# One tile of every fourth group gathered row by row: 96 rows by the sync engine, 32 by ScalarE's queue, 51 instead of 52 indirect gathers a round

**Profiler page.** One profiled execution on the slowest core, in us unless ns is written; L12 is line 12 of the kernel. 1 busy time (PEld: TensorE's weight loads), 2 busy tenths in 40 slices (PEclk: granted clock), 3 DMA queues, 4 the chain that ended last, 5 costly groups with the idle time before them and its releaser, 6 DMA issues.

```text
span 2564.3 us, 40356 instructions
## 1 busy us (share of the span) xinstructions
PE 2181.9 (85%) x12399; PEld 2057.9 (80%) x12400; DVE 1429.4 (56%) x2368; ACT 633.5 (25%) x1460; POOL 1598.0 (62%) x1667
## 2 busy tenths in 40 slices
PE   1789985558888888999999999999999999999998
PEld 1677773348888888888888888888888888888888
DVE  2699996724444444555555555555555555555554
ACT  0622225412222222222222222222222222222221
POOL 1000005477777777777777777777777777777773
PEclk7799996655555555555555555555555555555555
DMA  7699990122222222222222222222222222222221
GB/s 156 211 337 339 334 343 17 35 54 53 53 53 53 53 55 54 58 57 57 57 57 57 57 57 57 57 57 57 57 57 57 57 57 57 57 57 57 57 57 29
DMA packets 129467, 226.75 MB, mean 88 GB/s; under 512 B 62006, under 2 KB 87771, under 8 KB 129435
## 3 DMA queue, kind: packets, MB, share of 16 engines
q0 software_dynamic: 51584, 105.75, 16.2%
q1 hardware_dynamic: 77851, 120.60, 14.7%
HBM read 219.83 MB, written 6.40 MB: 88 GB/s over the span
## 4 chain that ended last, share of the span: by engine, by line
POOL 52%; issue 23%; PE 12%; DMA 5%; ACT 3%; DVE 2%; SPq 1%; ACTq 0%; DVEq 0%; POOLq 0%
POOL rows L510 52%; PE pB L565 7%; DMA rows<-h_table,srcs 3%; DMA X<-in_x_dram 2%; PE pA L684 1%; PE pD L733 1%; PE pA L575 1%; ACT onehot L828 1%; ACT onehot L857 1%; ACT onehot L817 1%; ACT rows L943 0%; PE pD L589 0%; PE pC L583 0%; PE pA L574 0%; SPq L365 0%
## 5 line engine op out<-in xcount | busy, mean ns | idle before, releaser
L510 POOL DMA_INDIRECT rows<-h_table,srcs x1612 | 1524.2, 946 | 516.0 <-issue 516.0
L733 PEld LDWEIGHTS pD<-work,rows 128*128 128x128 f32 x3224 | 748.2, 334 | 6.6 <-DVE work L1328 1.3
L733 PE MATMUL pD<-work,rows 128*128 128x56 f32 x3224 | 731.3, 402 | 1.1 <-DVE work L1328 1.1
L684 PE MATMUL pA<-ident,rows 128*128 128x128 f32 x1612 | 462.9, 431 | 219.0 <-DMA rows<-h_table,srcs 215.4
L988 ACT ACTIVATE work<-pA 128x512 f32<-128x512 f32 x496 | 256.3, 517 | 1571.7 <-PE pA L684 1564.2
L684 PEld LDWEIGHTS pA<-ident,rows 128*128 128x128 f32 x1612 | 316.0, 239 | 254.9 <-issue 213.6
L707 PE MATMUL pB<-QK,work 128*128 x1612 | 358.7, 418 | 0.7 <-ACT work L988 0.7
L707 PE MATMUL pC<-QK,work 128*128 x1612 | 356.7, 420 | 0.7 <-ACT work L988 0.7
L707 PEld LDWEIGHTS pB<-QK,work 128*128 128x128 f32 x1612 | 354.1, 333 | 1.1 <-issue 1.1
L707 PEld LDWEIGHTS pC<-QK,work 128*128 128x128 f32 x1612 | 351.3, 333 | 1.1 <-issue 1.1
L480 POOL TENSOR_TENSOR work<-sums_norms,rows 128x625 f32<-128x625 f32 x10 | 14.9, 1489 | 405.1 <-ACT rows L911 404.8
(11 more groups left out here) (152 smaller groups left out, 1670.0 us busy)
## 6 DMA issues: line engine op xcount, KB each, us to landing
rows<-in_edge_attr_dram SPq DMA_DIRECT2D x124, 832.0 KB, 6.5
rows<-h_table,srcs POOLq DMA_INDIRECT x1612
X<-in_x_dram SPq DMA_DIRECT2D x1, 3125.0 KB
h_table<-rows SPq DMA_DIRECT2D x10, 312.5 KB
work<-h_table SPq DMA_DIRECT2D x25, 125.0 KB
out_dram<-work SPq DMA_DIRECT2D x25, 125.0 KB
srcs<-in_src_dram SPq DMA_DIRECT2D x124, 6.5 KB, 1.7
QK<-in_dst_dram SPq DMA_DIRECT2D x1, 799.5 KB, 12.6
```

The lines of the kernel that those rows point to most:

```text
L510: pool.indirect_dma_start(out=rows[:, slot, j, :], out_offset=None, in_=h_table, in_offset=bass.IndirectOffsetOnAxis(ap=srcs[:, slot, j:j ...
L684: mm = pe.transpose(pA[:, 0, a * P:(a + 1) * P], rows[:, rows_slot, j, :], ident[:, :])
L733: mm = pe.matmul(agg_ps, rows[:, rows_slot, j, :], probs[:, j, :], start=(j == 0), stop=(j == J - 1))
```

**Timings so far.**

| what | value |
| --- | --- |
| profiled execution | 2566.28 us, span 2564.3 us |
| GpSimd (POOL) busy | 1598.0 us, 62% |
| TensorE (PE) busy | 2181.9 us, 85% |
| ScalarE (ACT) busy | 633.5 us, 25% |
| chain that ended last | POOL 52%, issue 23%, PE 12%, DMA 5% |
| indirect gathers | 1612, 946 ns each by mean |
| source loads, issue to landing | 124, 1.7 us by median |

**Reference program.**

```python
h = relu(layernorm(x))
q, k, v = h @ Wq.T, h @ Wk.T, h @ Wv.T
scores = sum(q[dst] * k[src], axis=1) / sqrt(d)
exp = exp(clip(scores - segment_max(scores, dst)[dst], -50, 50))
alpha = exp / (segment_sum(exp, dst)[dst] + 1e-9)
agg = segment_sum(v[src] * alpha[:, None], dst)
x = x + relu(agg @ Wp.T + bp + h)
```

**Change tried.** In slot 3 of each round, tile 12 is not gathered by GpSimd. Its 128 rows go to a buffer of their own, with two halves for alternate rounds, by 128 transfers of one row (512 bytes), whose address is a register loaded from the row's index. The sync engine issues 96 of them, 24 behind each of its four source loads; ScalarE's queue issues 32, as 8, 12 and 12, one round ahead. In round 0 the sync engine issues all 128. The indices are loaded into one partition by a strided transfer. The result's stores and the loads of `h` stand behind the second quarter of sync's rows, with a pair index one lower; the wait for the stored table stands ahead of the first source loads. Loops take two rounds a pass.

```diff
+ROW_SLOT = 3
+ROW_TILE = 12
+SP_ROWS = 96
+SP_LOADS = 12
+ACT_PARTS = (0, 8, 12, 12)
...
+        lone = spare3[:, 2 * PN + 2 * PAIR * D:]
+        lone_rows = lone[:, 0:2 * D].rearrange("p (s d) -> p s d", d=D)
+        lone_srcs = lone[0:1, 2 * D:4 * D].bitcast(I32).rearrange("p (s d) -> p s d", d=D)
+        act_srcs = lone[0:1, 4 * D:4 * D + 2 * (P - SP_ROWS)].bitcast(I32).rearrange("p (s d) -> p s d", d=P - SP_ROWS)
...
-        GATHER = 16 * J
+        GATHER = [16 * (J - 1 if i == ROW_SLOT else J) for i in range(RING)]
+        LONE_GATHER = 16 * P
+        assert ROUNDS % 2 == 1
...
-            def source_round(k):
+            def load_lone_sources(source, half):
+                with nc.allow_non_contiguous_dma(reason="one index of each partition, for the row addresses"):
+                    sp.dma_start(lone_srcs[:, half], source[:, ROW_TILE:ROW_TILE + 1].rearrange("p o -> o p")) \
+                        .then_inc(lone_srcs_loaded[half], 16)
+
+            def gather_lone_rows(half, quarter, rows):
+                for first in range(quarter * rows // RING, (quarter + 1) * rows // RING, SP_LOADS):
+                    count = min(SP_LOADS, (quarter + 1) * rows // RING - first)
+                    _, nodes = nc.values_load_multi_w_load_instructions(
+                        lone_srcs[0:1, half, first:first + count], engines=(mybir.EngineType.SP,), min_val=0, max_val=N - 1,
+                        skip_runtime_bounds_check_because="node indices of the graph, as for the indirect gathers")
+                    for p, node in enumerate(nodes):
+                        sp.dma_start(lone_rows[first + p:first + p + 1, half, :], h_table[bass.ds(node, 1), :]) \
+                            .then_inc(lone_gathered[half], 16)
+
+            def load_round(k, half, rounds, last=False, rows=SP_ROWS, pair=None):
+                sp.wait_ge(lone_srcs_loaded[half], (rounds + 1) * 16)
                 for i in range(RING):
-                    load_sources(group_sources(k * RING + i), i, [(gathered[i], k * GATHER)])
-
-            for g in range(RING):
-                load_sources(group_sources(g), g, [])
-            with sp.Fori(1, OUT_START) as k:
-                source_round(k)
+                    source = last_sources if last and i == RING - 1 else group_sources(k * RING + i)
+                    load_sources(source, i, [(gathered[i], k * GATHER[i])])
+                    if i == 0:
+                        wait_if(sp, agg_ready, (k - 1) * RING)
+                        sp.sem_inc(lone_turn, 1)
+                    gather_lone_rows(half, i, rows)
+                    if i == 1 and pair is not None:
+                        store_y(pair, pair)
+                        load_h(pair + 1, pair + 1)
+
+            last_sources = src[LAST:E].rearrange("(p j) -> p j", j=J)
+            load_lone_sources(group_sources(ROW_SLOT), 0)
+            load_lone_sources(group_sources(RING + ROW_SLOT), 1)
             sp.wait_ge(h2_stored, 16 * CHUNKS)
             load_h(0, 0)
-            source_round(OUT_START)
-            with sp.Fori(OUT_START + 1, ROUNDS - 1) as k:
-                source_round(k)
-                store_y(k - (OUT_START + 1), k - (OUT_START + 1))
-                load_h(k - OUT_START, k - OUT_START)
-            for g in range(G - RING, G - 1):
-                load_sources(group_sources(g), g % RING, [(gathered[g % RING], g // RING * GATHER)])
-            last_sources = src[LAST:E].rearrange("(p j) -> p j", j=J)
-            load_sources(last_sources, (G - 1) % RING, [(gathered[(G - 1) % RING], (G // RING - 1) * GATHER)])
-            for pair in range(LOOP_PAIRS - 2, PAIRS - 1):
+            load_round(0, 0, 0, rows=P)
+            EARLY = OUT_START // 2
+            with sp.Fori(0, EARLY) as h:
+                load_lone_sources(group_sources(h * 2 * RING + (2 * RING + ROW_SLOT)), 0)
+                load_round(h * 2 + 1, 1, h)
+                load_lone_sources(group_sources(h * 2 * RING + (3 * RING + ROW_SLOT)), 1)
+                load_round(h * 2 + 2, 0, h + 1)
+            h = EARLY
+            load_lone_sources(group_sources(h * 2 * RING + (2 * RING + ROW_SLOT)), 0)
+            load_round(h * 2 + 1, 1, h)
+            load_lone_sources(group_sources(h * 2 * RING + (3 * RING + ROW_SLOT)), 1)
+            load_round(h * 2 + 2, 0, h + 1)
+            with sp.Fori(EARLY + 1, (ROUNDS - 3) // 2) as h:
+                load_lone_sources(group_sources(h * 2 * RING + (2 * RING + ROW_SLOT)), 0)
+                load_round(h * 2 + 1, 1, h, pair=h * 2 - (2 * EARLY + 2))
+                load_lone_sources(group_sources(h * 2 * RING + (3 * RING + ROW_SLOT)), 1)
+                load_round(h * 2 + 2, 0, h + 1, pair=h * 2 - (2 * EARLY + 1))
+            load_lone_sources(last_sources, 0)
+            load_round(ROUNDS - 2, 1, ROUNDS // 2 - 1, pair=ROUNDS - 4 - OUT_START)
+            load_round(ROUNDS - 1, 0, ROUNDS // 2, last=True, pair=ROUNDS - 3 - OUT_START)
+            for pair in range(ROUNDS - 2 - OUT_START, PAIRS - 1):
                 store_y(pair, pair)
                 load_h(pair + 1, pair + 1)
             store_y(PAIRS - 1, PAIRS - 1)
...
                 for j in range(J):
+                    if slot == ROW_SLOT and j == ROW_TILE:
+                        continue
...
+            def row_tile(rows_slot, half, j):
+                if rows_slot == ROW_SLOT and j == ROW_TILE:
+                    return lone_rows[:, half, :]
+                return rows[:, rows_slot, j, :]
+
+            def turn_rows(rows_slot, times, m, turns, half=0, lone_times=0):
 
                 if turns[0] == 0:
-                    pe.wait_ge(gathered[rows_slot], gathers)
+                    pe.wait_ge(gathered[rows_slot], times * GATHER[rows_slot])
                 for q in turns:
-
+                    if rows_slot == ROW_SLOT and ROW_TILE in TURNS[q]:
+                        pe.wait_ge(lone_gathered[half], lone_times * LONE_GATHER)
                     wait_if(pe, rowsT_ready, m * 4 + q)
                     for a, j in enumerate(TURNS[q]):
-                        mm = pe.transpose(pA[:, 0, a * P:(a + 1) * P], rows[:, rows_slot, j, :], ident[:, :])
+                        mm = pe.transpose(pA[:, 0, a * P:(a + 1) * P], row_tile(rows_slot, half, j), ident[:, :])
                     mm.then_inc(rows_turned, 1)
...
+            def load_act_sources(source, half):
+                with nc.allow_non_contiguous_dma(reason="one index of a partition, for the row addresses"):
+                    act.dma_start(act_srcs[:, half], source[SP_ROWS:P, ROW_TILE:ROW_TILE + 1].rearrange("p o -> o p")) \
+                        .then_inc(act_srcs_loaded[half], 16)
+
+            def gather_act_rows(half, i, k):
+                first = sum(ACT_PARTS[:i])
+                if i == 1:
+                    act.wait_ge(agg_ready, k * RING)
+                    act.sem_inc(act_lone_turn, 1)
+                _, nodes = nc.values_load_multi_w_load_instructions(
+                    act_srcs[0:1, half, first:first + ACT_PARTS[i]], engines=(mybir.EngineType.Activation,),
+                    min_val=0, max_val=N - 1,
+                    skip_runtime_bounds_check_because="node indices of the graph, as for the indirect gathers")
+                for p, node in enumerate(nodes):
+                    p += SP_ROWS + first
+                    act.dma_start(lone_rows[p:p + 1, half, :], h_table[bass.ds(node, 1), :]) \
+                        .then_inc(lone_gathered[half], 16)
+
+            def ring_round(k, half, rounds, ahead=True, last=False, pair=None):
+                if ahead:
+                    act.wait_ge(act_srcs_loaded[1 - half], rounds * 16)
+                    act.sem_inc(act_lone_turn, 1)
                 for i in range(RING):
                     g = k * RING + i
                     if not (last and i == RING - 1):
@@ -1018,16 +1104,33 @@
                     exps(i % 2, g, 2)
                     if i == 1 and pair is not None:
                         copy_out_sums(pair, pair, k * RING)
-
+                    if ahead and i >= 1:
+                        gather_act_rows(1 - half, i, k)
...
+            def two_rounds(h, first_pair=None):
+                load_act_sources(group_sources(h * 2 * RING + (3 * RING + ROW_SLOT)), 1)
+                ring_round(h * 2 + 1, 1, h + 1, pair=first_pair)
+                load_act_sources(group_sources(h * 2 * RING + (4 * RING + ROW_SLOT)), 0)
+                ring_round(h * 2 + 2, 0, h + 2, pair=None if first_pair is None else first_pair + 1)
+
+            last_act_sources = src[LAST:E].rearrange("(p j) -> p j", j=J)
+            load_act_sources(group_sources(RING + ROW_SLOT), 1)
+            load_act_sources(group_sources(2 * RING + ROW_SLOT), 0)
+            act.wait_ge(h2_stored, 16 * CHUNKS)
```

(65 more changed lines are left out.)

**Predicted.** The prediction took GpSimd's indirect gathers to bound the kernel, with TensorE behind them. From 2566.0 us it took 38.7 for gathers saved and added 9.5 at the start: 2537 us, range 2526 to 2590.

**Effect.** Run time went up by 4.5%.

The changed kernel takes 2681.42 us (median of 4 runs, 2680.02 to 2682.43) against 2566.16 us before: 1.0448 times as long, interval 1.0435 to 1.046. One gather in 52 went away, and the kernel became 115 us slower.

What follows compares the result with a forecast made beforehand.

Steps and rivals of the forecast that it cites:

- Each round gets one gather shorter, 38.7 us in 31 rounds, on the path that sets the end: GpSimd's gathers in each round: 51 of 1.25 us instead of 52, 63.7 us a round, saving 38.7 us over 31 rounds.
- Rows cost 0.5 to 0.6 us, so 96 rows and some 4 us of other work are below a round of 63.7 us and hidden: Sync's issues in each round: 96 rows take 48 to 58 us, source loads and store 4 us, hidden below 63.7 us.
- The start costs 9.5 us, 2.5 for source loads that come later and 7 for the rows of round 0: Start and round 0: source loads behind the stored-table wait, 2.5 us; sync issuing all 128 rows, about 7 us.
- It ends slower if a row costs 0.75 us: Sync's rounds: 76 us each, feeding GpSimd late, about 2900 us in all; break-even near 0.64 us a row; slower 0.30.
- ScalarE's 12 rows: ScalarE's queue in a group: 12 rows at 0.55 us take 6.6 us, barely fitting its 8.18 us wait before the first copy.

**Why the prediction was wrong.**

The main cause: the load of `h` was put behind sync's wait for a free row buffer and 48 of its row issues, and came too late for VectorE's finish of a result pair. With that load and the result's store moved ahead of both, and nothing else changed, the kernel took 2535.41 us instead of 2681.42: 146 us, more than the whole slowdown. VectorE had waited 282.1 us for it, in 22 rounds.

- **Each round gets one gather shorter, 38.7 us in 31 rounds, on the path that sets the end: right as a mechanism.** With the store and load where they don't hurt, a round is 63.8 us against 65.0 before, and GpSimd runs without stops again. In the changed kernel it held only until rounds began to finish pairs, near 1000 us of the span.

- **Rows cost 0.5 to 0.6 us, so 96 rows and some 4 us of other work are below a round of 63.7 us and hidden: right on the price, and the step that failed.** A quarter of 24 rows, its index loads and its source load repeat every 1580.74 - 1568.21 = 12.5 us, 0.52 us a row. But the sum counted only sync's busy time against the round. It gave the source loads and the store 4 us, gave the later load of `h` no term, and didn't ask when that load would be issued, nor when it was needed. In the trace sync's issues follow the order of the program. Sync first waits until the row buffer is free, with no transfer issued for 19 us in a round near 1550 us of the span, then issues 24 rows, a source load, 24 rows and the store. In that round the load went out at 1592.57 and released VectorE at 1596.93, and VectorE had been ready since 1584.23. Sync had time to spare, 333.2 us of waiting in 22 rounds or 15 us a round, and the load was late all the same. The Trainium skill's page "DMA: Bandwidth & Descriptors", section "Anatomy of one DMA — SWDGE (gpsimd) path", says that DMA engines do not wait on semaphores and that any such wait happens on the issuing sequencer before dispatch. That section follows transfers issued by GpSimd; for sync's the trace agrees: between 1548.99 and 1568.21 sync issued no transfer at all, the load of `h` included.

- **Why 13 us of lateness cost 7 us a round.** A round was 70.6 us in the changed kernel and 63.8 with the load early, 6.8 us more, while VectorE waited some 12.9 us (257.9 / 20). The trace shows where most of the rest went: TensorE had waited 148.0 us for gathered rows between 900 and 2500 us before, 6 us a round, and waited 24.0 us in the changed kernel, about 1 us a round. What set the 70.6 us is a circle that leaves GpSimd out. From the load of `h` at 1520.95 to the next at 1592.57 it took 71.6 us: 4.8 until VectorE had `h`, 41.4 until VectorE, TensorE and ScalarE had brought the round's sums to an end and so freed the row buffer for sync, and 25.4 of sync's 48 rows, with their index loads, a source load and the store. One quarter of 12.5 us more makes 83.1 us from the mean of 70.6; with the load one quarter later a round measured 82.9 us, and the kernel took 2950.95 us. Whether the wait for the row buffer would do harm without the 48 rows was not run. By the same numbers, as an estimate, that circle would take 70.6 - 25.4 = 45.2 us, less than the 63.75 us in which GpSimd issues 51 gathers, and so cost nothing.

- **The start costs 9.5 us, 2.5 for source loads that come later and 7 for the rows of round 0: right, a little large.** GpSimd's first gather came 3.5 us later, at 514.52 instead of 511.01, and its longer stops in the first round and ahead of the second add 0.3, 1.0 and 3.1 us: 7.8 us in all. (The 7 us were also more than the prediction's own figures give: four times 17.6 - 16.2 us is 5.6.) So 2567.0 - 38.7 + 7.8 = 2536 us, which is what the kernel takes with the load ahead of the rows (2535.41) and with the load behind them but asked for one pair earlier, as in the kernel before (2536.47).

- **It ends slower if a row costs 0.75 us: the wrong danger.** The result was slower, but at a row price of 0.52 us, inside the estimate. The moved load was not slow by itself either: in the kernel before, without rows, the store and load in their new place gave 2567.1 against 2567.0 us. It takes both, a load put near its deadline and a wait with 48 issues put ahead of it.

**What to carry to other kernels.**

When work is added to an engine that issues transfers, add up its time and also follow each transfer behind it in program order: what the engine waits for first, when the transfer is then issued and lands, and when its reader is ready. Put transfers with a near deadline ahead of bulk issues and ahead of waits for free buffers, or ask for them a round early. An engine with idle time left can still be the one that everybody waits for. If its wait ends on work that needs the transfer behind it, as here, add up the whole circle and compare it with the round.

**What the runs showed of the hardware that was not expected.**

An issue of one row of 512 bytes takes sync 0.228 us by median and ScalarE's queue 0.213, half of the 0.43 us of a 64 KB load; the spacing of 24 rows in 10.82 us is 0.45 us each, with moves of registers and a load of 12 indices (1.0 us by median) between them. ScalarE's 12 rows took 4.53 us in the trace, where the prediction had 6.6. And 128 more transfers a round didn't slow GpSimd's gathers: 0.944 us before and after.
